# Lane numbers of the one-hot read from PSUM, and sums in four banks, in a chain of graph layers

## What was changed

In all passes but the maximum pass, the one-hot reads the lane numbers from the first 128 columns of PSUM bank 7 in place of the SBUF tile `iota_n`. They are copied there by VectorE at the start of each such pass. The other operand (the local targets) and the result stay in SBUF. To keep bank 7 free, the sums of the plain and relate passes turn over four banks in place of eight, as those of the attend passes did already; TensorE's wait for a free bank follows the same number.

```diff
-BANKS = {"max": 8, "plain": 8, "relate": 8, "attend": 4}
+BANKS = {"max": 8, "plain": 4, "relate": 4, "attend": 4}
...
         EDM_ps = ps[:, 6, 0:U * 2 * H]
+        iota_ps = ps[:, 7, 0:P]
...
                     v.tensor_tensor((NE if kind == "max" else OH)[:, g * U:(g + 1) * U, :],
-                                    iota_n[:, :].unsqueeze(1).to_broadcast([P, U, P]), local.to_broadcast([P, U, P]),
+                                    (iota_n[:, :] if kind == "max" else iota_ps).unsqueeze(1).to_broadcast([P, U, P]), local.to_broadcast([P, U, P]),
                                     ALU.not_equal if kind == "max" else ALU.is_equal).then_inc(s_oh, 1)
...
+                if kind != "max":
+                    L(v.tensor_copy(iota_ps, iota_n[:, :]))
                 one_hot(0, 0, 0)
```

## The program it belongs to

```python
x = _layernorm(x + _L0(x))   # attention with one head, max / exp / sum over edges of a node
x = _layernorm(x + _L1(x))   # three convolutions, normed by degree
x = _layernorm(x + _L2(x))   # three attention layers of four heads
x = _layernorm(x + _L3(x))   # messages times relation rows, summed by target
# the sum over edges, in all of them:
out = jax.ops.segment_sum(weight[:, None] * h[src], dst, num_segments=n)
```

## Baseline

| what | value |
|---|---|
| time, median of 3 runs | 8145.31 us (8137.32 to 8147.84) |
| the profiled execution: its time, its span | 8168.15 us, 8166.4 us |
| busy: VectorE (DVE) | 5399.1 us, 66% |
| busy: GpSimd (POOL) | 5228.1 us, 64% |
| busy: TensorE matmul (PE) | 4767.1 us, 58% |
| busy: ScalarE (ACT) | 938.3 us, 11% |
| chain that ended last, by engine | POOL 44%, issue 23%, DVE 15%, DMA 10%, PE 7% |
| chain that ended last, largest line | L516 on POOL (the gathers), 40% |
| one-hot L1317 with `rec_dst` | 392 instructions, median 1218 ns |

### Profiler output for the unedited kernel

The page is one execution under the profiler, slowest core; times in us unless marked ns, Lnnn a source line. Parts: engine busy times, 40 slices in busy tenths (PEclk is TensorE's granted clock), DMA queues, the critical chain, the costliest instruction groups (busy, mean ns, idle before and its releaser), DMA issues.

```text
span 8166.4 us, 104107 instructions
## 1 busy us (share of the span) xinstructions
PE 4767.1 (58%) x26022; PEld 3299.8 (40%) x26022; DVE 5399.1 (66%) x12661; ACT 938.3 (11%) x1655; POOL 5228.1 (64%) x4886
## 2 busy tenths in 40 slices
PE   0364555557755774765677456774566456663664
PEld 0354224444434442443344344444444344442343
DVE  7866984347773445445444787778878697776666
ACT  0010000002221001000000102220122102220001
POOL 3887307777776776777777707773377607764771
PEclk9856985557766666565665667776777668776667
DMA  1000000013345335334433633335233623335662
GB/s 43 2 2 2 5 21 2 2 19 98 98 107 136 102 101 132 101 102 107 128 102 101 142 106 89 98 97 145 72 98 98 134 79 98 98 80 146 196 194 65
DMA packets 408119, 723.88 MB, mean 89 GB/s; under 512 B 108974, under 2 KB 259959, under 8 KB 408055
## 3 DMA queue, kind: packets, MB, share of 16 engines
q0 software_dynamic: 217760, 522.02, 26.0%
q1 hardware_dynamic: 190295, 201.12, 7.9%
HBM read 632.57 MB, written 89.75 MB: 88 GB/s over the span
## 4 chain that ended last, share of the span: by engine, by line
POOL 44%; issue 23%; DVE 15%; DMA 10%; PE 7%; DVEq 1%; ACT 0%; POOLq 0%; ACTq 0%; SPq 0%
POOL G L516 40%; POOL early L532 4%; DMA early<-relation_table,rec_dst 3%; DMA relation_rows<-early 2%; DMA G<-node_table,rows 2%; DVE G L1537 2%; PE ps L786 1%; DVE HY L1160 1%; DVE HY L1162 1%; PE ps L588 1%; DVE HY L1159 1%; PE ps L730 1%; DVE HY L1529 1%; DMA G<-score_table,rows 1%; DVE OHK L1526 1%
## 5 line engine op out<-in xcount | busy, mean ns | idle before, releaser
L516 POOL DMA_INDIRECT G<-node_table,rows x3080 | 3127.7, 1015 | 1608.8 <-issue 911.8
L789 PE MATMUL ps<-HY,OHA 128*128 128x264 f32 (+1 forms) x4400 | 1725.8, 540 | 1019.1 <-DVE HY L1385 670.7
L1400 DVE TENSOR_TENSOR acc<-acc,ps 128x256 f32 (+2 forms) x3520 | 1488.0, 423 | 1205.3 <-PE ps L786 1035.5
L789 PEld LDWEIGHTS ps<-HY,OHA 128*128 128x128 f32 x4400 | 1050.7, 260 | 1503.8 <-DVE HY L1385 874.4
L786 PE MATMUL ps<-G,OHA 128*128 128x256 f32 x2640 | 1229.1, 615 | 619.9 <-DMA G<-node_table,rows 587.3
L786 PEld LDWEIGHTS ps<-G,OHA 128*128 128x128 f32 x2640 | 719.0, 301 | 1129.0 <-DVE acc L1400 654.4
L1385 DVE TENSOR_TENSOR HY<-G,EX 128x512 f32<-128x512 f32 x880 | 608.0, 691 | 436.2 <-DMA G<-node_table,rows 407.9
L516 POOL DMA_INDIRECT G<-score_table,rows x440 | 439.1, 998 | 445.3 <-ACT rows L906 323.7
L495 POOL DMA_INDIRECT records_src<-stage,idx x425 | 613.1, 1443 | 143.8 <-issue 121.9
L532 POOL DMA_INDIRECT early<-relation_table,rec_dst x440 | 569.5, 1294 | 211.7 <-DMA relation_rows<-early 108.3
L516 POOL DMA_INDIRECT G<-node_table_scaled,rows x440 | 457.7, 1040 | 245.5 <-issue 131.3
(11 more groups left out here) (391 smaller groups left out, 6270.1 us busy)
## 6 DMA issues: line engine op xcount, KB each, us to landing
relation_rows<-early SPq DMA_DIRECT2D x440, 128.5 KB, 3.8
HY<-relation_rows SPq DMA_DIRECT2D x55, 1028.0 KB, 6.2
G<-node_table,rows POOLq DMA_INDIRECT x3080, 2.8
OHA<-source_low_rows SPq DMA_DIRECT2D x165, 256.0 KB, 3.2
node_table<-HY SPq DMA_DIRECT2D x7, 3200.0 KB, 14.2
G<-score_table,rows POOLq DMA_INDIRECT x440, 2.3
early<-relation_table,rec_dst POOLq DMA_INDIRECT x440, 4.4
G<-node_table_scaled,rows POOLq DMA_INDIRECT x440, 2.8
```

What stands on the lines that cost most here:

```text
L516: pool.indirect_dma_start(out=d_(k), out_offset=None, in_=t_, in_offset=bass.IndirectOffsetOnAxis(ap=rows[:, k, c_:c_ + 1], axis=0)).then_ ...
L789: last = nc.tensor.matmul(ps[:, bank, 0:w], OH[:, s, :], M[:, s, 0:w], start=True, stop=True)
L1400: ins = v.tensor_tensor(part, part, ps[:, k % BANKS[kind], 0:w], ALU.add)
```

## Measured

Run time went down by 1.5%.

The changed kernel takes 8022.06 us (median of four runs, 8003.89 to 8028.05) against 8145.21 us for the kernel before (four runs too): a ratio of 0.9847, 95% interval 0.9829 to 0.9864. It is faster, by 123 us where 200 us were forecast, and just above the forecast range.

The account below looks back on a forecast made before the run. GpSimd's gathers were taken to set the pace in the gather passes. Of 240 us of gather excess, 180 us (node table) and 20 us (relate pass) would go, giving 7945 us, range 7895 to 8020 us.

Parts of the forecast that it names:

- 200 us were forecast: Gather passes: the gain counted as 180 us, plus 20 us in the relate pass, giving 7945 us.
- the forecast range: Whole kernel: 7895 to 8020 us around the predicted 7945 us.
- GpSimd bounds the gather passes: Gather passes: GpSimd's gathers set the pace, 0.96 us each undisturbed and 0.30 us to the next.
- each gather waits only for issue: Gather passes: nothing else delays a gather's start, so nearly all of the 240 us excess is on the path.
- the one-hot holds a gather because both its inputs are in SBUF: Gathers starting inside the 1.22 us one-hot take 1.65 to 1.70 us; one operand in PSUM should hold none.
- 180 us of the 200 us in the node-table gathers would go: Node-table gathers: excess over 0.95 us each, 3080 of them, is 200 us; 180 us of it counted as gain.
- messages catch some gathers: Messages, both operands in SBUF, still hold some gathers, in the relate pass most; a part of the excess stays.
- 20 us would go in the relate pass: Relate pass: 440 gathers have 40 us of excess over 0.95 us each; 20 us of it counted as gain.
- four banks suffice and that PSUM does not slow the one-hot: Plain pass: two tiles every 2.5 us, two drains 0.98 us, TensorE seldom waits; no sign PSUM lengthens the one-hot.
- the wait of 0.3 us in each group of the plain and relate passes: Rival: gathers not freed, TensorE waits behind one-hots in 220 groups, giving about 8210 us; slower had chance 0.03.

## Afterwards

### Why the forecast had the direction and the mechanism, but too much of a gain

**The main cause.** VectorE instructions whose two inputs are both in SBUF hold GpSimd's gathers, and in the gather passes one gather after the other sets the time. With the one-hot's lane numbers in PSUM the one-hot holds none: gather time summed over all passes fell from 4024.5 to 3899.9 us, by 125 us, and the kernel's time by 123 us. In the attend passes most of what this freed was lost again, since the messages (gathered rows times weights, both in SBUF) held 333 gathers for 113 us where they had held 105 for 34 us. With the weights in PSUM as well the kernel took 7918.0 us and the attend gathers 417 us a pass, which is their undisturbed pace.

**That GpSimd bounds the gather passes: right.** Idle time before the node-table gathers stayed (1608.8 and 1603.2 us), and what was taken off all gathers' durations, 125 us, came off the passes and the time (123 us each). The forecast also said that each gather waits only for issue. The page books 911.8 us of the idle time to that; by the trace, 671 us lie before the first gathers of the seven attend and plain passes, so within a pass it holds.

**That the one-hot holds a gather because both its inputs are in SBUF: right.** The only thing that changed for the instruction was where one input lies; it takes 1.22 us either way. In the maximum pass, whose one-hot still has both inputs in SBUF, 52 gathers stayed held (23 us over before, 20 us after). The three plain passes, where no message runs, went from 1304.1 to 1248.0 us of gathers, which is the time of 3 x 440 undisturbed ones of 946 ns. The Trainium skill, "SBUF — State Buffer", section "Who interferes with whom", says that a VectorE instruction with two SBUF inputs contends with a GpSimd instruction that reads SBUF, and that one with at most one SBUF input, outside VectorE's two-port performance modes, does not. The traces agree: 1.65 us and 0.94 us for a gather that starts inside the one-hot, and 1.35 us inside a message with two SBUF inputs.

**That 180 us of the 200 us in the node-table gathers would go: wrong, 101 us went.** This is the mis-sized term. The forecast said that messages catch some gathers and that a part stays, the relate pass most, and left 20 us for it in these gathers, without working it out. By the trace messages held 34 us in the attend passes before the change and 113 us after it. Measured against undisturbed gathers of 946 ns, the plain passes gave up the whole of their excess (55 us), and the attend passes 45 us of 159 us. There the two kinds of hold replace one another, which the forecast did not reckon with. With only the weights in PSUM the kernel took 8139.9 us, 0.2% less than before: messages held nothing, and one-hots went from 125 to 150 us of hold. The trace of the kernel before shows how a hold can shield others. A gather held by the one-hot ends about 0.82 us after it, the next one starts 0.30 us later, and the message that follows the one-hot in VectorE's program runs between two starts:

```profile
6902.43 0.95 POOL L516 DMA_INDIRECT G<-node_table,rows  x1 [0.30 <-issue]
...
6902.96 0.68 DVE L1385 TENSOR_TENSOR HY<-G,EX 128x512 f32<-128x512 f32 x1
...
6903.69 0.94 POOL L516 DMA_INDIRECT G<-node_table,rows  x1 [0.30 <-issue]
```

In the changed kernel gathers go on at 1.25 us from start to start past the one-hot (6794.74, 6795.99, 6797.24 us), and the third falls inside a message (from 6797.08 us). That the holds replace one another in the attend passes is shown by the runs; that this meeting of starts is the reason in all groups was only read from the timelines.

**That 20 us would go in the relate pass: right.** Its gathers fell from 457.7 to 437.5 us. Its messages multiply two SBUF tiles, and the 21 us that are left over 440 undisturbed gathers (416.2 us) are theirs by the trace. They held 80 gathers for 20 us before and 89 for 21 us after: here the messages' share did stay as it was. Why the holds do not replace one another in this pass was not tested.

**That four banks suffice and that PSUM does not slow the one-hot: right.** With the banks alone changed the kernel took 8146.9 us, a ratio of 0.9995 (0.9985 to 1.0005), so the wait of 0.3 us in each group of the plain and relate passes, which the forecast named as the way to a slower kernel, did not come. The one-hot's median was 1218 ns before and after.

### What to carry to other kernels

When instructions of one engine hold another, list all that can hold it, not only the one that the trace blames now: where several follow one another, taking away one can let the stream run on into the next, and the excess that the trace books to each need not be the price of removing it alone. Here a small operand of VectorE's two-input instructions moved to a free PSUM bank was worth 1.5% for the one-hot, almost nothing (0.2%) for the attend messages, and 2.9% for both. A stream that is paced by itself (0.95 us of gather and 0.30 us to the next) has a floor that can be written down, and the distance to it, pass by pass, tells what is still held.

### What the runs showed of the hardware that was not expected

- The hold depends on which of the two starts first, and it is one-sided. In the attend passes of the changed kernel the line lies near 0.04 us. A gather that starts up to then after a message (whose inputs are both in SBUF) takes its 0.95 us, and the message takes up to 0.77 us where others take 0.69 us. A gather that starts later is held, for up to 1.47 us in all. One that starts together with the message, from the timeline:

```profile
6787.26 0.72 DVE L1386 TENSOR_TENSOR HY<-G,EX 128x512 f32<-128x512 f32 x1
6787.26 0.95 POOL L517 DMA_INDIRECT G<-node_table,rows  x1 [0.31 <-issue]
```

- A held gather ends 0.82 us after the VectorE instruction that held it (0.81 to 0.84 us for all 519 gathers that start well inside a one-hot or an attend message in the kernel before). Most of its 0.95 us is then still to do, which suggests that it is held near its start. In the same trace a gather that starts in the last 0.1 us of an attend message is not longer than others (21 of them, 0.95 us at most).
- An operand in PSUM cost VectorE nothing in either instruction: 1220 ns on average before and 1219 ns in the changed kernel for the one-hot, 691 ns before and 685 ns with its weights in PSUM for the attend message.
